# Differential attention: the join of two partial row sums on GpSimd replaced by accumulation on TensorE

## The chip, the cores and the metric

One Trainium2 chip, one of its cores. The metric is the device time of one execution, in microseconds (us), the median of several. Matrix products run on TensorE (PE in the profile; PEld is its weight load), elementwise work on VectorE (DVE), ScalarE (ACT) and GpSimd (POOL), and SyncE (SP) issues the DMAs.

## What is computed

A two-layer model on x of shape (2, 256, 48, 48). The change touches the first layer alone, a differential attention with 8 heads over N = 2304 positions, for a batch of 2:

```python
attn1 = softmax(einsum('bhnd,bhmd->bhnm', Q1, K1) * scale)
attn2 = softmax(einsum('bhnd,bhmd->bhnm', Q2, K2) * scale)
out = einsum('bhnm,bhmd->bhnd', attn1 - lam * attn2, V)
out = out / sqrt(mean(out * out) + EPS) * rms_scale * (1 - LAMBDA_INIT)
y = einsum('oc,bcn->bon', out_w, out)
```

Both softmaxes need, for each query, the sum of its exponentials over all 2304 keys. That sum is what the change is about. After this layer come a projection, a causal attention with a recurrence and a gate, and a routed FFN; they stay as they are.

## The kernel before

`differential_attention` handles 16 (batch, head) pairs. The queries of each are cut into 6 chunks of T = 384, so there are CHUNKS = 96 chunks. In a chunk the keys are 18 tiles g = 0 to 17 of 128 rows (STEPS = 18), taken in 6 batches of 3, and the instruction streams of all engines are laid out in 6 slots. The two softmaxes j = 0, 1 lie side by side: a tile of exponentials `probs` is 128 keys x 768, columns 0 to 383 for j = 0 and the rest for j = 1.

TensorE, in each slot, issues: six score matmuls (L398, fp32r, into a ring of 3 PSUM banks) alternating with three pairs of matmuls whose maximum is taken for a later chunk (L408, into two `max_ps` buffers), then six fp32 matmuls that apply the values to the `probs` of the batch before (L434, two tiles of 64 columns side by side in the array). In slot 4 (ROWS_AT) it also writes the row maxima (L420). In slot 1 (SUMS_AT) it ends with `sums` of the chunk before: for j = 0, 1 a 128x64 matrix of ones times a 128x384 half of `row_sum` (L444), which adds over the 128 partitions. An fp32 matmul shows as two records each of load and matmul.

ScalarE takes the exponentials (L506), the result (`take_out`, L520) and the sums (`take_sums`, L526). VectorE reduces each pair of `max_ps` (L586, three in a slot); each buffer is free for TensorE only when the reduction has read it (s_red).

The sum over the 18 tiles is split. VectorE takes tiles 3, 7, 11, 15 in three adds (`add_up`, L605), after its reductions in slots 1, 3 and 5; the third writes `sum_dve`. GpSimd takes the other 14 tiles in 13 adds (L658) into `run_pool`, and then a 14th instruction (L663) adds `run_pool` and `sum_dve` into `row_sum`. That last one waits for VectorE's third add (s_accd), for GpSimd's own last add (s_accp), and for TensorE's earlier `sums` to have read `row_sum` (s_ring). TensorE's `sums` waits for it (s_accp, L442). ScalarE may write the `probs` buffer of tile g only when the add that read tile g-9 is done (PBUF = 9).

From the sums the SP queue stores, reshapes and spreads the reciprocals by DMA (`invert_sums`, L349), VectorE inverts them in slot 2 (L609) and multiplies the result in slot 4 (L616). In slot 2 of every sixth chunk VectorE also scales the next head's values (L580). The loop of 12 chunks is unrolled and turned 8 times. The phase stands between whole-kernel blocks, so what it takes is added to the span.

Of the kernel before, what the change touches and what calls it, by code (L numbers as in the profile page):

```python
# [9 lines left out]
ALU = mybir.AluOpType  # L10
# [3 lines left out]
P = 128  # L14
# [4 lines left out]
T = 384  # L19
# [5 lines left out]
VD = 2 * HD  # L25
# [213 lines left out]
def differential_attention(nc, qk_hi, qk_lo, v_rows, lambdas, ident, row_sums, row_factors, o_rows):  # L239
# [10 lines left out]
    PBUF = 9  # L250
# [4 lines left out]
    SLOTS = 2 * STEPS + 3  # L255
# [2 lines left out]
    SCALE = HD ** -0.5  # L258
    on_dve = [g for g in range(STEPS) if g % 4 == 3]
    on_pool = [g for g in range(STEPS) if g not in on_dve]  # L260
    ND, NPOOL = len(on_dve) - 1, len(on_pool)
    add_after = {1: 1, 3: 2, 5: 3}

    def slot_of(q, g, j):
# [10 lines left out]
    def slot_of_sums(q):  # L275
        return SLOTS * (q + 1) + LEAD + 2 * BATCH * (SUMS_AT + 1)
# [7 lines left out]
    with ExitStack() as ctx:  # L284
        sb, ps, sem = tools(nc, ctx, "diff")
# [2 lines left out]
        vs = [sb(f"vs{i}", [P, NT, 2, VD]) for i in range(2)]  # L288
        probs = [sb(f"probs{i}", [P, 2 * T]) for i in range(PBUF)]
        run_pool = sb("run_pool", [P, 2 * T])  # L290
        row_sum = sb("row_sum", [P, 2 * T])
        run_dve = sb("run_dve", [P, 2 * T])
        sum_dve = sb("sum_dve", [P, 2 * T])
        maxes = [sb(f"maxes{i}", [P, 2 * SUB, NC // 2]) for i in range(2)]
# [30 lines left out]
        with nc.Block() as block:  # L325
# [60 lines left out]
            def _(pe):  # L386
                pe.sem_inc(s_ring, SLOTS)
                pe.sem_inc(s_pv, BATCH)
                pe.wait_ge(s_ones, 9)
                pe.wait_ge(s_ident, 1)  # L390

                def score(par, q, c, g, j):
# [46 lines left out]
                def sums(q, at, bank):  # L439

                    pe.wait_ge(s_taken, at + 1)
                    pe.wait_ge(s_accp, (q + 2) * NPOOL)  # L442
                    for j in range(2):
                        mm = pe.matmul(ring[bank][VD * j:VD * (j + 1), 0:T], ones[:], row_sum[:, j * T:(j + 1) * T],  # L444
                                       start=True, stop=True, tile_position=(0, VD * j))
                    mm.then_inc(s_ring, 1)

                def scores_and_pairs(score_of, pair_of):
# [98 lines left out]
            @block.vector  # L547
            def _(dve):
                dve.sem_inc(s_red, 2)
                dve.sem_inc(s_accd, ND)  # L550
                for par in range(2):
                    for j in range(2):
                        dve.memset(ks[par][j][ROWS:ROWS + 1, :].bitcast(F32), 1.0).then_inc(s_ones, 1)
                dve.memset(ones[:], 1.0).then_inc(s_ones, 1)
                dve.memset(neg_lam[:], 0.0).then_inc(s_ones, 1)

                dve.memset(out_ps[:, 0:T], 0.0).then_inc(s_ones, 1)
                dve.memset(out_sb[:], 0.0).then_inc(s_ones, 1)

                dve.wait_ge(s_const, 16)  # L560
                dve.tensor_copy(ident_r[:], ident_sb[:]).then_inc(s_ident, 1)

                def lambdas_ready():
                    dve.wait_ge(s_lamin, 16 * 4)
                    step = Chain(dve, s_lam)
                    for i in range(2):
                        ins = dve.tensor_tensor(lam_prod[:, i, :], lam_in[:, 2 * i, :], lam_in[:, 2 * i + 1, :], ALU.mult)
                    step.link(ins)
                    step.link(dve.tensor_reduce(lam_sum[:], lam_prod[:].rearrange("p i (h d) -> p i h d", d=HD),
                                                AX.X, ALU.add))  # L570
                    dve.wait_ge(s_lamexp, 1)
                    step.link(dve.tensor_tensor(lam_diff[:], lam_exp[:, 1, :], lam_exp[:, 0, :], ALU.subtract))
                    dve.wait_ge(s_ones, 9)
                    for b in range(B):
                        ins = dve.tensor_scalar(neg_lam[:, b * H0:(b + 1) * H0], lam_diff[:], -LAMBDA_INIT, None, ALU.add)
                    step.link(ins)

                def scale_values(par, n, loads):
                    dve.wait_ge(s_ld[par], loads)
                    dve.tensor_scalar(vs[par][:, :, 1, :], vs[par][:, :, 0, :], neg_lam[:, bass.ds(n, 1)],  # L580
                                      None, ALU.mult).then_inc(s_vs, 1)

                def max_pair(q, u, side):
                    dve.wait_ge(s_mx, q * PAIRS + u + 1)
                    row, h = u // (NC // 2), u % (NC // 2)
                    dve.tensor_reduce(maxes[side][:, row:row + 1, h], max_ps[u % 2][:, :, 0:T], AX.XY,  # L586
                                      ALU.max).then_inc(s_red, 1)

                def negate(q, side, first=False):

                    if not first:
                        dve.wait_ge(s_ring, slot_of_rows(q - 1) + 2 + SLOTS)
                    dve.wait_ge(s_red, q * PAIRS + PAIRS + 2)
                    dve.tensor_reduce(neg_max[:], maxes[side][:], AX.X, ALU.max, negate=True).then_inc(s_neg, 1)

                def add_up(q, i):
                    g = on_dve[i]
                    dve.wait_ge(s_taken, slot_of(q, g, 1) + 1 + BANKS)
                    dve.wait_ge(s_accd, (q + 1) * ND + i - 1)
                    if i == ND:  # L600

                        dve.wait_ge(s_accp, (q + 1) * NPOOL)
                    acc = probs[on_dve[0] % PBUF] if i == 1 else run_dve
                    to = sum_dve if i == ND else run_dve
                    dve.tensor_tensor(to[:], acc[:], probs[g % PBUF][:], ALU.add).then_inc(s_accd, 1)  # L605

                def invert(q):
                    dve.wait_ge(s_compact, (q + 2) * 16)
                    dve.reciprocal(compact_inv[:], compact[:]).then_inc(s_inv, 1)  # L609

                def normalise(q):

                    dve.wait_ge(s_recip, (q + 2) * 32)
                    dve.wait_ge(s_oev, q + 2)
                    dve.wait_ge(s_st_o, (q + 1) * 16 + 1)
                    dve.tensor_tensor(normed[:], out_sb[:], recip[:], ALU.mult).then_inc(s_norm, 1)  # L616

                for u in range(PAIRS):
                    max_pair(0, u, 0)
                negate(0, 0, first=True)  # L620
                lambdas_ready()
                scale_values(0, 0, LOADS * 16)
                for u in range(2 * BATCH):
                    max_pair(1, u, 1)
                with dve.Fori(0, HEADS // 2) as i:
                    for m in range(2 * NC):
                        q, par, c = i * (2 * NC) + m, m // NC, m % NC
                        for slot in range(BATCHES):
                            ahead, us = pairs_at(slot)
                            for u in us:  # L630
                                max_pair(q + ahead, u, (m + ahead) % 2)
                            if slot in add_after:
                                add_up(q, add_after[slot])
                            if slot == NEGATE_AT:
                                negate(q + 1, (m + 1) % 2)
                            if slot == COMPACT_AT:
                                invert(q - 1)
                                if c == NC - 1:
                                    scale_values(1 - par, i * 2 + par + 1, (i + 1 + par) * LOADS * 16)
                            if slot == NORMAL_AT:  # L640
                                normalise(q - 1)
                invert(CHUNKS - 1)
                normalise(CHUNKS - 1)

            @block.gpsimd
            def _(pool):

                pool.sem_inc(s_accp, NPOOL)
                pool.memset(row_sum[:], 1.0).then_inc(s_ones, 1)

                with pool.Fori(0, CHUNKS) as q:
                    for i, g in enumerate(on_pool):
                        if i == 0:
                            continue
                        pool.wait_ge(s_taken, slot_of(q, g, 1) + 1 + BANKS)
                        pool.wait_ge(s_accp, (q + 1) * NPOOL + i - 1)
                        acc = probs[on_pool[0] % PBUF] if i == 1 else run_pool
                        pool.tensor_tensor(run_pool[:], acc[:], probs[g % PBUF][:], ALU.add).then_inc(s_accp, 1)  # L658
                    pool.wait_ge(s_accd, (q + 2) * ND)
                    pool.wait_ge(s_accp, (q + 2) * NPOOL - 1)  # L660

                    pool.wait_ge(s_ring, slot_of_sums(q - 1) + 1 + SLOTS)
                    pool.tensor_tensor(row_sum[:], run_pool[:], sum_dve[:], ALU.add).then_inc(s_accp, 1)  # L663


def run_stages(eng, order, stage):
# [1547 lines left out]
```

## Time and profile before

| | us |
|---|---|
| median of 3 runs | 5614.09 |
| lowest and highest of them | 5601.72, 5615.48 |
| the profiled execution | 5616.61 |
| its span, first to last instruction | 5614.9 |
| differential attention, from its loop's start to its last sums | about 285 to 3141 |
| mean granted clock of TensorE, share of full speed | 0.962 |

| engine | busy us over the span |
|---|---|
| PE | 5223.9 |
| DVE | 3487.5 |
| POOL | 3064.7 |
| ACT | 2375.6 |

Busy time is the union of an engine's instructions. A timeline line gives start and duration in us, the engine, the source line, output <- inputs, the count merged in it, and in brackets the idle time before it with what ended it. The chain of waits that the page follows back from the last instruction reaches only into the last phase, so the phase in question is read from its own stretch.

### The profile page before, as it was taken

The numbers are of one execution on the slowest core, as the hardware profiler recorded it, in microseconds if no ns is written. First come the engines' busy times: TensorE is split into PE (matmuls) and PEld (weight loads), VectorE is DVE, ScalarE is ACT, GpSimd is POOL, SyncE is SP. The second block draws the span as 40 slices with busy tenths as digits, with TensorE's granted clock in tenths as the row PEclk, the third lists the DMA queues.
The fourth block names the chain that finished last, engine by engine and source line by source line (L and its number), as shares of the span: only waits on it lengthen the run. The fifth ranks groups of instructions, "written<-read, shape, count | busy, mean of one in ns | idle before, by whom it ended". The sixth has DMA issues, their size and how long they took to land. (4 is left out here: it accounts for less than half of the span.)

```text
span 5614.9 us, 83831 instructions
## 1 busy us (share of the span) xinstructions
PE 5223.9 (93%) x23692; PEld 3075.5 (55%) x23692; DVE 3487.5 (62%) x4368; ACT 2375.6 (42%) x5273; POOL 3064.7 (55%) x1603
## 2 busy tenths in 40 slices
PE   8799999999999999999999698799997998888799
PEld 4455555555555555555555344455654555555355
DVE  3477777777777777777776355554553445445384
ACT  3255555555555555555555222233332333333332
POOL 0089899998998999989999400355553000000000
PEclk9799999999999999999999788899998999999899
DMA  5611111111111111111111355421222000000101
GB/s 218 197 44 39 32 31 44 45 36 30 37 45 40 31 39 39 43 40 32 31 44 45 90 158 161 123 63 31 55 63 71 6 23 20 19 22 11 47 9 51
DMA packets 239461, 309.81 MB, mean 55 GB/s; under 512 B 86976, under 2 KB 221386, under 8 KB 231122
## 3 DMA queue, kind: packets, MB, share of 16 engines
q1 hardware_dynamic: 239060, 304.85, 19.7%
q8 instruction: 205, 3.36, 0.3%
q14 instruction: 196, 1.61, 0.1%
HBM read 190.69 MB, written 114.08 MB: 54 GB/s over the span
## 5 line engine op out<-in xcount | busy, mean ns | idle before, releaser
L658 POOL TENSOR_TENSOR diff_run_pool<-diff_run_pool,diff_probs 128x768 f32<-128x768 f32 x1152 | 2246.5, 1950 | 112.7 <-ACT diff_probs L506 23.9
L586 DVE TENSOR_REDUCE diff_maxes<-diff_max 128x1 f32<-128x768 f32 x1752 | 1571.1, 951 | 700.3 <-PE diff_max L408 699.4
L506 ACT ACTIVATE diff_probs<-diff_ring 128x384 f32<-128x384 f32 x3462 | 1398.0, 495 | 865.6 <-PE diff_ring L398 831.6
L434 PE MATMUL diff_out_ps<-diff_probs,diff_vs 128*64 128x384 f32 x6912 | 1251.8, 498 | 0.0
L398 PE MATMUL diff_ring<-diff_qs,diff_ks 97*128 97x384 f32 x3462 | 1075.1, 385 | 17.4 <-issue 10.1
L408 PE MATMUL diff_max<-diff_ks,diff_qs 96*128 96x384 f32 x3504 | 948.0, 352 | 40.8 <-DMA diff_vs<-v_rows 32.2
L398 PEld LDWEIGHTS diff_ring<-diff_qs,diff_ks 97*128 97x128 f32 x3462 | 606.1, 188 | 546.0 <-issue 356.1
L434 PEld LDWEIGHTS diff_out_ps<-diff_probs,diff_vs 128*64 128x64 f32 x6912 | 447.5, 137 | 545.4 <-issue 342.1
L408 PEld LDWEIGHTS diff_max<-diff_ks,diff_qs 96*128 96x128 f32 x3504 | 609.4, 192 | 87.0 <-issue 33.0
L2051 POOL MEMSET ffn_before<- 128x128 f32 x1 | 0.2, 205 | 987.8 <-POOLq L63 987.8
L1307 DVE TENSOR_REDUCE causal_maxes<-causal_max 128x1 f32<-128x384 f32 x522 | 281.1, 552 | 317.1 <-PE causal_max L1185 191.7
L1385 POOL TENSOR_TENSOR causal_run_sum<-causal_run_sum,causal_probs 128x768 f32<-128x768 f32 x180 | 330.6, 1837 | 159.3 <-ACT causal_probs L1278 159.3
L1278 ACT ACTIVATE causal_probs<-causal_scores 128x384 f32<-128x384 f32 x504 | 227.7, 489 | 409.9 <-PE causal_scores L1168 275.6
L663 POOL TENSOR_TENSOR diff_row_sum<-diff_run_pool,diff_sum_dve 128x768 f32<-128x768 f32 x96 | 176.6, 1840 | 145.2 <-DVE diff_sum_dve L605 119.9
L1184 PE MATMUL causal_max<-causal_ka,causal_qa 128*128 128x384 f32 x522 | 211.4, 405 | 40.2 <-DVE causal_ident_bf L1301 34.3
L1196 PE MATMUL causal_out_ps<-causal_probs,causal_vs 128*64 128x384 f32 x1008 | 217.4, 511 | 0.0
L658 POOL TENSOR_TENSOR diff_run_pool<-diff_probs 128x768 f32<-128x768 f32 x96 | 174.6, 1819 | 54.0 <-ACT diff_probs L506 46.4
L1167 PE MATMUL causal_scores<-causal_qa,causal_ka 128*128 128x384 f32 x504 | 195.9, 389 | 0.0
L977 POOL TENSOR_TENSOR mid_o_in<-mid_o_one,mid_o_two 128x1536 f32<-128x1536 f32 x12 | 41.2, 3431 | 261.8 <-DMA mid_o_two<-o_rows 225.6
L605 DVE TENSOR_TENSOR diff_run_dve<-diff_run_dve,diff_probs 128x768 f32<-128x768 f32 x96 | 182.5, 1901 | 0.0
L1184 PEld LDWEIGHTS causal_max<-causal_ka,causal_qa 128*128 128x128 f32 x522 | 100.7, 193 | 148.5 <-DVE causal_maxes L1307 86.2
L1185 PE MATMUL causal_max<-causal_kb,causal_qb 96*128 96x384 f32 x522 | 177.6, 340 | 0.0
(228 smaller groups left out, 6028.8 us busy)
## 6 DMA issues: line engine op xcount, KB each, us to landing
diff_qs<-qk_hi SPq DMA_DIRECT2D x68, 288.0 KB, 4.4
diff_ks<-qk_hi SPq DMA_DIRECT2D x68, 288.0 KB, 6.1
diff_recip<-row_factors SPq DMA_DIRECT2D x194, 96.0 KB, 2.8
o_rows<-diff_normed SPq DMA_DIRECT2D x97, 192.0 KB, 1.8
qk_hi<-proj_hi SPq DMA_DIRECT2D x12, 1536.0 KB, 5.8
qk_lo<-proj_lo SPq DMA_DIRECT2D x12, 1536.0 KB, 9.6
causal_qa<-qk_hi SPq DMA_DIRECT2D x120, 96.0 KB, 2.5
diff_qs<-qk_lo SPq DMA_DIRECT2D x34, 288.0 KB, 5.3
```

The costliest lines, as they stand in the source:

```text
L398: pe.matmul(ring[bank][:, 0:T], ks[par][j][:, g * P:(g + 1) * P], qs[par][j][:, c * T:(c + 1) * T], start=True, stop=True).then_inc(s_ring, 1)
L408: mm = pe.matmul(max_ps[u % 2][:, k, 0:T], qs[par][j][0:ROWS, c * T + s * P:c * T + (s + 1) * P], ks[par][j][0:ROWS, keys], start=True, st ...
L434: mm = pe.matmul(out_ps[VD * j:VD * (j + 1), 0:T], vs[par][:, g, j, :], probs[g % PBUF][:, j * T:(j + 1) * T], start=g == 0, stop=g == STE ...
L506: act.activation(probs[g % PBUF][:, j * T:(j + 1) * T], ring[bank][:, 0:T], ACT.Exp, scale=SCALE).then_inc(s_taken, 1)
L586: dve.tensor_reduce(maxes[side][:, row:row + 1, h], max_ps[u % 2][:, :, 0:T], AX.XY, ALU.max).then_inc(s_red, 1)
L658: pool.tensor_tensor(run_pool[:], acc[:], probs[g % PBUF][:], ALU.add).then_inc(s_accp, 1)
L1167: pe.matmul(to, ka[par][j][:, keys], qa[j][:, cols], start=True, stop=False)
L1184: pe.matmul(to, qa[j][:, queries], ka[par][j][:, keys], start=True, stop=False)
L1196: mm = pe.matmul(out_ps[DH * j:DH * (j + 1), 0:T], vs[z // NC][:, g, j, :], probs[(first[z] + g) % PBUF][:, j * T:(j + 1) * T], start=g == ...
L1278: act.activation(probs[at % PBUF][:, j * T:(j + 1) * T], scores[(2 * at + j) % BANKS][:, 0:T], ACT.Exp, scale=SCALE).then_inc(s_exp, 1)
L1307: dve.tensor_reduce(maxes[z % 2][:, j * SUB + s:j * SUB + s + 1, k], max_ps[at % BANKS][:, 0:T], AX.X, ALU.max).then_inc(s_red, 1)
L1385: pool.tensor_tensor(to[:], acc[:], probs[at % PBUF][:], ALU.add).then_inc(s_acc, 1)
```

## The change

GpSimd's add of `run_pool` and `sum_dve` goes. Its 13th add writes `sum_pool` instead of `run_pool`, and both `sum_pool` and `sum_dve` are multiplied by the ones on TensorE, accumulating in one bank: four matmuls where there were two. TensorE now waits for VectorE's third add too; the wait for the earlier `sums` moves to the last add of GpSimd and of VectorE. `sum_dve` is cleared once at the start.

```diff
-    ND, NPOOL = len(on_dve) - 1, len(on_pool)
+    ND, NPOOL = len(on_dve) - 1, len(on_pool) - 1
...
-        row_sum = sb("row_sum", [P, 2 * T])
+        sum_pool = sb("sum_pool", [P, 2 * T])
...
-                pe.wait_ge(s_ones, 9)
+                pe.wait_ge(s_ones, 10)
...
                     pe.wait_ge(s_accp, (q + 2) * NPOOL)
-                    for j in range(2):
-                        mm = pe.matmul(ring[bank][VD * j:VD * (j + 1), 0:T], ones[:], row_sum[:, j * T:(j + 1) * T],
-                                       start=True, stop=True, tile_position=(0, VD * j))
+                    pe.wait_ge(s_accd, (q + 2) * ND)
+                    for part in (sum_pool, sum_dve):
+                        for j in range(2):
+                            mm = pe.matmul(ring[bank][VD * j:VD * (j + 1), 0:T], ones[:], part[:, j * T:(j + 1) * T],
+                                           start=part is sum_pool, stop=part is sum_dve, tile_position=(0, VD * j))
...
                     if i == ND:
 
-                        dve.wait_ge(s_accp, (q + 1) * NPOOL)
+                        dve.wait_ge(s_ring, slot_of_sums(q - 1) + 1 + SLOTS)
...
-                pool.memset(row_sum[:], 1.0).then_inc(s_ones, 1)
+                pool.memset(sum_pool[:], 1.0).then_inc(s_ones, 1)
+                pool.memset(sum_dve[:], 0.0).then_inc(s_ones, 1)
...
-                        pool.tensor_tensor(run_pool[:], acc[:], probs[g % PBUF][:], ALU.add).then_inc(s_accp, 1)
-                    pool.wait_ge(s_accd, (q + 2) * ND)
-                    pool.wait_ge(s_accp, (q + 2) * NPOOL - 1)
-
-                    pool.wait_ge(s_ring, slot_of_sums(q - 1) + 1 + SLOTS)
-                    pool.tensor_tensor(row_sum[:], run_pool[:], sum_dve[:], ALU.add).then_inc(s_accp, 1)
+                        if i == NPOOL:
+
+                            pool.wait_ge(s_ring, slot_of_sums(q - 1) + 1 + SLOTS)
+                        to = sum_pool if i == NPOOL else run_pool
+                        pool.tensor_tensor(to[:], acc[:], probs[g % PBUF][:], ALU.add).then_inc(s_accp, 1)
```

## Rows read from the trace of the kernel before

**Rows 1.** The page: TensorE by slices; one costly group, busy, mean ns, idle before.

```profile
PE   8799999999999999999999698799997998888799
...
L408 PE MATMUL diff_max<-diff_ks,diff_qs 96*128 96x384 f32 x3504 | 948.0, 352 | 40.8 <-DMA diff_vs<-v_rows 32.2
```

**Rows 2.** Busy time by stretch: length, PE, PEld, DVE, ACT, POOL, clock, DMA, GB/s.

```profile
285.00:3141.00 2856.00, 2830.05 (x14774) 1683.86 (x14770) 2141.76 (x2317) 1551.57 (x3834) 2591.87 (x1341) 0.99 0.16 38
```

**Rows 3.** Waits from 285 to 3141: us in total, times, longest.

```profile
POOL diff_row_sum L663 <- DVE diff_sum_dve L605: 119.9, 72, 3.4
...
ACT diff_probs L506 <- POOL diff_run_pool L658: 31.3, 14, 2.2
...
PEld diff_max L408 <- DVE diff_maxes L586: 22.5, 65, 1.6
...
PE diff_ring L444 <- POOL diff_row_sum L663: 3.0, 1, 3.0
```

**Rows 4.** Timeline of TensorE around one `sums`, and one slot without it.

```profile
524.15 2.16 PE L434 MATMUL diff_out_ps<-diff_probs,diff_vs 128*64 128x384 f32 x12
526.14 0.81 PE L444 MATMUL diff_ring<-diff_row_sum,diff_ones 128*64 128x384 f32 x4
526.88 0.62 PE L398 MATMUL diff_ring<-diff_qs,diff_ks 97*128 97x384 f32 x2
...
529.46 2.16 PE L434 MATMUL diff_out_ps<-diff_probs,diff_vs 128*64 128x384 f32 x12
531.54 0.62 PE L398 MATMUL diff_ring<-diff_qs,diff_ks 97*128 97x384 f32 x2
```

**Rows 5.** Timeline of ScalarE, line 526, once a chunk: three pairs of neighbours.

```profile
292.06 0.49 ACT L526 ACTIVATE diff_sums<-diff_ring 128x384 f32<-128x384 f32 x1 [2.50 <-PE diff_ring L444]
321.65 0.49 ACT L526 ACTIVATE diff_sums<-diff_ring 128x384 f32<-128x384 f32 x1 [2.51 <-PE diff_ring L444]
...
527.00 0.49 ACT L526 ACTIVATE diff_sums<-diff_ring 128x384 f32<-128x384 f32 x1 [2.53 <-PE diff_ring L444]
556.20 0.49 ACT L526 ACTIVATE diff_sums<-diff_ring 128x384 f32<-128x384 f32 x1 [2.50 <-PE diff_ring L444]
...
1483.90 0.49 ACT L526 ACTIVATE diff_sums<-diff_ring 128x384 f32<-128x384 f32 x1 [2.52 <-PE diff_ring L444]
1513.36 0.49 ACT L526 ACTIVATE diff_sums<-diff_ring 128x384 f32<-128x384 f32 x1 [2.50 <-PE diff_ring L444]
```

**Rows 6.** Timeline of VectorE in those chunks: second add, then the next reductions.

```profile
300.22 2.44 DVE L605 TENSOR_TENSOR diff_run_dve<-diff_run_dve,diff_probs 128x768 f32<-128x768 f32 x1
...
302.66 2.67 DVE L586 TENSOR_REDUCE diff_maxes<-diff_max 128x1 f32<-128x768 f32 x3
...
535.16 1.11 DVE L605 TENSOR_TENSOR diff_run_dve<-diff_run_dve,diff_probs 128x768 f32<-128x768 f32 x1
...
537.22 2.69 DVE L586 TENSOR_REDUCE diff_maxes<-diff_max 128x1 f32<-128x768 f32 x3 [0.86 <-PE diff_max L408]
...
1492.05 2.33 DVE L605 TENSOR_TENSOR diff_run_dve<-diff_run_dve,diff_probs 128x768 f32<-128x768 f32 x1
...
1494.39 2.67 DVE L586 TENSOR_REDUCE diff_maxes<-diff_max 128x1 f32<-128x768 f32 x3
```

**Rows 7.** Timeline of GpSimd: adds that waited for ScalarE, and two joins.

```profile
298.11 10.24 POOL L658 TENSOR_TENSOR diff_run_pool<-diff_run_pool,diff_probs 128x768 f32<-128x768 f32 x5 [0.92 <-ACT diff_probs L506]
311.73 1.84 POOL L663 TENSOR_TENSOR diff_row_sum<-diff_run_pool,diff_sum_dve 128x768 f32<-128x768 f32 x1 [3.37 <-DVE diff_sum_dve L605]
...
1503.45 1.84 POOL L663 TENSOR_TENSOR diff_row_sum<-diff_run_pool,diff_sum_dve 128x768 f32<-128x768 f32 x1 [1.46 <-DVE diff_sum_dve L605]
```

**Rows 8.** Timeline of the last chunk: third add, join, sums.

```profile
3135.42 1.90 DVE L605 TENSOR_TENSOR diff_sum_dve<-diff_run_dve,diff_probs 128x768 f32<-128x768 f32 x1
...
3137.56 1.80 POOL L663 TENSOR_TENSOR diff_row_sum<-diff_run_pool,diff_sum_dve 128x768 f32<-128x768 f32 x1 [1.05 <-DVE diff_sum_dve L605]
...
3139.51 1.55 PE L444 MATMUL diff_ring<-diff_row_sum,diff_ones 128*64 128x384 f32 x4 [2.97 <-POOL diff_row_sum L663]
```

More of the change, by code:

```diff
@@ L572, in lambdas_ready @@
                     step.link(dve.tensor_tensor(lam_diff[:], lam_exp[:, 1, :], lam_exp[:, 0, :], ALU.subtract))
-                    dve.wait_ge(s_ones, 9)
+                    dve.wait_ge(s_ones, 10)
                     for b in range(B):
```

## The prediction

> **What bounds the kernel now.** I read four views, from coarse to fine. The page first: TensorE is at 9 tenths in the slices that belong to the differential attention [rows 1]. The stretch of that phase says it sharper: of 2856 us TensorE is busy 2830, at 0.99 of full clock, GpSimd 2592, VectorE 2142, ScalarE 1552 [rows 2]. GpSimd looks nearly as full, so the list of waits comes next, to see which of the two the others wait for [rows 3]. GpSimd's join L663 waited 120 us for VectorE's third add, in 72 chunks: slack, not pace. In the other direction TensorE waited for the join once, for 3.0 us, and ScalarE for GpSimd's adds 31 us in 14 places. A busy share made of modelled ends is not proof, so last the timeline of TensorE [rows 4]: from the first L434 matmul of a slot to the next slot's first score it takes 531.54 - 529.46 = 2.08 us, and in the slot with `sums` 526.88 - 524.15 = 2.73 us. Nothing stands between: TensorE works through its own list. What it issues is the time.
>
> One other thing moves the pace, and it is GpSimd's, through VectorE. The time between neighbouring `take_sums` is the length of a chunk [rows 5]. There are 96 such intervals. 52 are like 1513.36 - 1483.90 = 29.46 us (mean 29.44), 24 like 556.20 - 527.00 = 29.20, and 8, the first whole chunk of each turn of the loop, like 321.65 - 292.06 = 29.59 (mean 29.57). The rest are 4 of 30.0, 7 across a turn of the loop with a mean of 33.8, and a short last one. What differs is VectorE's second add, L605 [rows 6]. In the quick chunk it takes 1.11 us and the next reductions then have 0.86 us of idle before them. In the usual chunk it takes 2.33 us, the reductions begin with no idle ahead of them, and TensorE waits for a `max_ps` buffer: 65 such waits, 22.5 us in all, 0.35 each [rows 3]. In the slowest kind it takes 2.44 us.
>
> The add is long when GpSimd's add of the same kind is under way at its start. The Trainium skill, "SBUF — State Buffer", section "SBUF: two separate sides", says that VectorE with two SBUF inputs and GpSimd share a port pair as an exclusive lock, and whoever starts first holds it for the whole instruction. The durations 1.11, 2.33 and 2.44 agree. By that rule alone one would expect a gain here, since a GpSimd instruction goes; whether it is one is the question of the third part below.
>
> **The change part by part.**
>
> *Two more matmuls in `sums`.* The present pair costs 2.73 - 2.08 = 0.65 us of TensorE's list [rows 4]. The second pair has the same form, weights and length, and only accumulates, as L434 does; three such pairs of L434 with their tail fill the 2.08 us above, so at most 0.69 each. During it VectorE and ScalarE have nothing to give: ScalarE stands idle 2.5 us before it takes each `sums` [rows 5]. Nothing covers it, so the whole of it is on the path. It runs 97 times: 97 x 0.65 = +63.1 us. Bounds: the page's rows show no pair under 0.65 at full clock; the last pair, at half clock, took 1.55 with its tail [rows 8]. From below I cannot exclude that the array overlaps both pairs; then it is 0. I take 0.65, since the slot shows exactly this instruction.
>
> *The join goes.* 1.84 us of GpSimd per chunk, and its wait. It stands in slot 0, from 1503.45 in the usual chunk, beside reductions that do not slow [rows 7], one and a half slots ahead of the `sums` that reads it. TensorE never waited for it but in the last chunk. There, VectorE's third add ended at 3135.42 + 1.90 = 3137.3, and `sums` began at 3139.51 after 2.97 us idle [rows 8]. Without the join it can begin about 2.0 us sooner; but TensorE is then at half clock, so its second pair costs some 0.65 more than in the first part. Net -1.4 us.
>
> *GpSimd's place in time.* Now its first add of a chunk follows the join, and the join follows VectorE's third add, so GpSimd trails ScalarE by most of a slot and its adds run on without a gap. After the change it has 13 adds instead of 14 instructions in a chunk longer by 0.65, and need not stop for VectorE. At 2592/96 = 27.0 us a chunk less 1.84, it needs about 25.2 of 30. It catches up and then waits for ScalarE in every slot. That state exists in this trace: right after the loop's first chunk began, GpSimd was caught up and waited 0.92 us for ScalarE, at 298.11, ahead of five adds [rows 7]. The first of the five began at 298.11, so the second at about 300.0 (298.11 + 1.84 + a short gap), and VectorE's second add met it at 300.22, near its start, and took 2.44 us, the most of any [rows 6]. ScalarE's exponentials, GpSimd's start and VectorE's second add are then all tied to TensorE's slot 3, so this meeting repeats in every chunk. Hence I price every chunk like those first ones, plus the pair: the 52 usual chunks lose 29.57 - 29.44 = 0.13 each (6.8 us), the 24 quick ones 0.36 or so (8.6 us), the 8 nothing, the 11 longer ones 0.13 each (1.4 us). +16.8 us. Bounds: if the meeting is shifted the other way and every chunk is quick, it is 52 x 0.24 + 8 x 0.36 + 11 x 0.24 = 18.0 us of gain; if the add has to wait some 0.2 us longer than 2.44, another 19 us of loss. VectorE's third add, now 0.95 us or so while GpSimd stands, will meet one of GpSimd's adds too; the next reductions have 1.1 us of idle ahead of them, so I count nothing for it.
>
> *The waits.* TensorE's new wait for VectorE's third add is met long before: in the last chunk's pattern that add ends a few us after the last slot begins, and `sums` comes at the end of slot 1 of the next chunk. Behind it queue the next scores, so it would matter if it were late; only in the last chunk is it (counted). The waits of GpSimd's and VectorE's last adds for the earlier `sums` stand four slots after that `sums`. Nothing. `take_sums` on ScalarE, the four DMAs behind it on SP and VectorE's inversion in slot 2 start 0.65 us later, and so does slot 2 itself: no change. Should a lag arise, VectorE's in-order queue would stand at L609 and the reductions behind it would hold TensorE.
>
> *The extra memset.* One at the start, behind loads for which TensorE stood 32.2 us [rows 1]. Nothing.
>
> **Sum.** 63.1 + 16.8 - 1.4 = +78.5 us. Against the profiled execution, 5616.6, that is 5695.1; its span was 5614.9 and 1.7 us lie around it. It stands 2.5 us over the median of the runs shown, so against that median, 5614.1, it is 5692.6. I say 5693, 1.4% slower.
>
> **The rivals.**
>
> *Only the pair counts, or the phases fall well.* The relief of GpSimd brings what the port lock suggests, and VectorE's second add meets a gap. For it: 24 chunks of this trace ran so. Against it: they ran so with GpSimd trailing. With no change of phase 63.1 - 1.4 gives 5676; with every chunk quick a further 18 less, 5658.
>
> *The path gets worse elsewhere.* The 7 turns of the loop cost 33.8 - 29.44 = 4.4 us each over a usual chunk, 30.6 in all. TensorE's list per turn grows, and its idle moments come at other places. If each turn costs twice as much: 5693 + 31 = 5724.
>
> *The other side: faster.* The second pair hides in TensorE's pipeline, in slot 1 behind L434 and the first pair, and GpSimd's relief is all that is left. At no cost of the pair and every chunk quick: 5614 - 18 - 2 = 5594. It decides at a pair cost of (18 + 2)/97 = 0.21 us; the rows show 0.65 for its twin.
>
> *It does nothing:* pair and relief cancel, at a pair of about 0.2 us, 5614. It needs the same overlap.
>
> **How the numbers follow.** Forecast 0.61 (5682 to 5710), phases fall well 0.28 (5658 to 5682), worse elsewhere 0.07, faster 0.02, nothing 0.02. The range 5660 to 5715 leaves out the worse end, the two small cases and the edge of the good one. A difference under 0.3%, 17 us, can't be told from none in this kernel. Faster 0.02, same 0.02, slower 0.96.
>
> **What would show it.** Right: in the slot with `sums`, 3.4 us from the first L434 matmul to the next score; chunks of 30.2 us with little spread; L605's first two forms at a mean near 2.4 us; GpSimd's adds idle before them on ScalarE, over 200 us in sum; waits of L408's loads for VectorE in nearly all chunks. Wrong: an unchanged 2.7 us in that slot (the pair is free); chunks at 29.85 (phases fell well); new waits of TensorE for L605 or L658.

## The result, and the profile after

The changed kernel takes 5680.31 us, median of 4 runs (5673.34 to 5684.01), against 5611.66 of the kernel before on the same chip (5601.72 to 5615.48): 1.0124 times as long, 95% interval 1.0106 to 1.0141, 68.7 us more. The forecast was 78.5 us more. The profiled execution has a span of 5680.1 us against 5614.9, 65.2 more. Its mean granted clock is 0.965 against 0.962, so the clock does not account for the loss; at the turns of the loop it took some of it off, as shown below.

The diff adds lines: L444 is now L446, L526 is L528, L586 is L588, L605 is L607, and GpSimd's adds are L665. The list of waits from 280 us to the end of the phase answers to [rows 3]:

```profile
POOL diff_run_pool L665 <- ACT diff_probs L508: 450.5, 419, 3.1
...
PEld diff_max L408 <- DVE diff_maxes L588: 41.9, 112, 0.4
...
ACT diff_probs L508 <- POOL diff_run_pool L665: 35.1, 15, 2.4
...
PE diff_max L408 <- DVE diff_maxes L588: 13.9, 80, 0.2
```

GpSimd, which waited for ScalarE 19 times before, now waits for it 419 times. What it stands is no gain to any other engine: ScalarE waits for GpSimd 35.1 us where it was 31.3. TensorE's weight loads wait for VectorE's reductions 41.9 us instead of 22.5, its matmuls 13.9 us instead of 5.1, and there is no join left to wait for.

The timeline of TensorE over one `sums` and one slot without it answers to [rows 4]:

```profile
1501.66 2.16 PE L434 MATMUL diff_out_ps<-diff_probs,diff_vs 128*64 128x384 f32 x12
1503.74 0.62 PE L398 MATMUL diff_ring<-diff_qs,diff_ks 97*128 97x384 f32 x2
...
1506.31 2.16 PE L434 MATMUL diff_out_ps<-diff_probs,diff_vs 128*64 128x384 f32 x12
1508.30 0.81 PE L446 MATMUL diff_ring<-diff_sum_pool,diff_ones 128*64 128x384 f32 x4
1508.94 0.81 PE L446 MATMUL diff_ring<-diff_sum_dve,diff_ones 128*64 128x384 f32 x4
1509.69 0.62 PE L398 MATMUL diff_ring<-diff_qs,diff_ks 97*128 97x384 f32 x2
```

The slot without `sums` still takes 1503.74 - 1501.66 = 2.08 us. The one with it takes 1509.69 - 1506.31 = 3.38, 0.65 more than the 2.73 of before; the second pair starts 0.64 us after the first.

One chunk later `take_sums` follows at 1540.01 (timeline of ScalarE, answers to [rows 5]):

```profile
1509.81 0.49 ACT L528 ACTIVATE diff_sums<-diff_ring 128x384 f32<-128x384 f32 x1 [3.16 <-PE diff_ring L446]
...
1540.01 0.49 ACT L528 ACTIVATE diff_sums<-diff_ring 128x384 f32<-128x384 f32 x1 [3.15 <-PE diff_ring L446]
```

This is 30.20 us, and there are no longer two kinds of chunk: of the 96 intervals 80 lie between 30.20 and 30.25, 8 (the third of every turn of the loop) between 30.32 and 30.37, 7 cross a turn of the loop, one is the short last.

The timelines of VectorE, GpSimd and TensorE around slot 3 of this chunk show why no chunk is quick any more (answers to [rows 6, 7]):

```profile
1517.96 2.44 DVE L607 TENSOR_TENSOR diff_run_dve<-diff_run_dve,diff_probs 128x768 f32<-128x768 f32 x1
...
1520.40 2.67 DVE L588 TENSOR_REDUCE diff_maxes<-diff_max 128x1 f32<-128x768 f32 x3
```

```profile
1515.85 8.14 POOL L665 TENSOR_TENSOR diff_run_pool<-diff_run_pool,diff_probs 128x768 f32<-128x768 f32 x4 [0.90 <-ACT diff_probs L508]
```

```profile
1521.40 0.61 PE L408 MATMUL diff_max<-diff_ks,diff_qs 96*128 96x384 f32 x2 [0.18 <-DVE diff_maxes L588]
```

GpSimd waits 0.90 us for the exponentials of slot 3 and then runs four adds without a gap. VectorE's second add comes at 1517.96, just after the second of the four has begun, and takes 2.44 us. The reductions follow with no idle ahead of them, and TensorE stands 0.18 us for a `max_ps` buffer, with its weight loads held up as well.

### The profile page after: what moved, and what is told of

Same layout as the page of the kernel before. It is cut to its first block and busy times, and to the rows that moved or that the text cites. A ratio compares the mean times of both kernels' runs of the same rounds, so it can differ in the third digit from the quotient of the medians.

```text
span 5680.1 us, 84416 instructions
## 1 busy us (share of the span) xinstructions
PE 5285.3 (93%) x24080; PEld 3100.6 (55%) x24080; DVE 3639.8 (64%) x4368; ACT 2375.7 (42%) x5273; POOL 2868.7 (51%) x1508
## 5 line engine op out<-in xcount | busy, mean ns | idle before, releaser
L665 POOL TENSOR_TENSOR diff_run_pool<-diff_run_pool,diff_probs 128x768 f32<-128x768 f32 x1056 | 2040.3, 1932 | 424.9 <-ACT diff_probs L508 363.0
L588 DVE TENSOR_REDUCE diff_maxes<-diff_max 128x1 f32<-128x768 f32 x1752 | 1570.4, 950 | 617.2 <-PE diff_max L408 616.7
L665 POOL TENSOR_TENSOR diff_run_pool<-diff_probs 128x768 f32<-128x768 f32 x96 | 174.2, 1814 | 132.9 <-ACT diff_probs L508 132.9
L607 DVE TENSOR_TENSOR diff_run_dve<-diff_probs 128x768 f32<-128x768 f32 x96 | 233.5, 2432 | 0.0
L607 DVE TENSOR_TENSOR diff_run_dve<-diff_run_dve,diff_probs 128x768 f32<-128x768 f32 x96 | 232.4, 2420 | 0.0
L665 POOL TENSOR_TENSOR diff_sum_pool<-diff_run_pool,diff_probs 128x768 f32<-128x768 f32 x96 | 186.8, 1946 | 15.2 <-POOL diff_run_pool L665 15.2
```

What stands on the lines that cost most here:

```text
L665: pool.tensor_tensor(to[:], acc[:], probs[g % PBUF][:], ALU.add).then_inc(s_accp, 1)
```

## The experiments

The times are medians of 4 to 11 executions, but for one kernel that was executed once, beside the kernel before on the same chip (5612.31 us for the first four, 5614.02 for the rest). Between kernels of the two groups, medians alone can be off by that difference of 1.7 us.

### The pair alone

```diff
+        zeros = sb("zeros", [P, 2 * T])
...
-                    for j in range(2):
-                        mm = pe.matmul(..., ones[:], row_sum[:, j * T:(j + 1) * T], start=True, stop=True, ...)
+                    for part in (row_sum, zeros):
+                        for j in range(2):
+                            mm = pe.matmul(..., ones[:], part[:, j * T:(j + 1) * T],
+                                           start=part is row_sum, stop=part is zeros, ...)
```

`zeros` is cleared once at the start.

> The kernel before, its join on GpSimd kept, with a second pair of matmuls in sums that adds a tile of zeros in the same bank: the pair alone, nothing taken from GpSimd. Theory (the pair costs 0.65 us of TensorE per chunk, and the rest of the loss comes from GpSimd, freed of the join, meeting VectorE's second add): TensorE takes 3.38 us instead of 2.73 from the first value matmul to the next score in the slot with sums, and since GpSimd still trails, and VectorE's second add now comes 0.65 us later in GpSimd's row of adds, that add is no longer than 1.9 us; chunks of 29.85 us, 45 to 63 us slower than before, 6 to 25 us faster than the changed kernel. Rival (the join's removal costs and saves nothing): chunks of 30.1 to 30.2, the same time as the changed kernel within 5 us. Rival (the pair overlaps): no slower than before.

Measured: 5663.26 us, 1.0095 times before (1.0079 to 1.0110), 51.0 us slower. 64 of the 96 intervals are 29.82 to 29.85 us; the first of every turn is still 30.2, and two more of each turn 29.95 to 30.02. The timeline of VectorE and of GpSimd in one of them:

```profile
1509.07 1.68 DVE L607 TENSOR_TENSOR diff_run_dve<-diff_run_dve,diff_probs 128x768 f32<-128x768 f32 x1
...
1511.13 2.69 DVE L588 TENSOR_REDUCE diff_maxes<-diff_max 128x1 f32<-128x768 f32 x3 [0.29 <-PE diff_max L409]
```

```profile
1499.89 18.47 POOL L661 TENSOR_TENSOR diff_run_pool<-diff_run_pool,diff_probs 128x768 f32<-128x768 f32 x9
1520.19 1.84 POOL L666 TENSOR_TENSOR diff_row_sum<-diff_run_pool,diff_sum_dve 128x768 f32<-128x768 f32 x1 [1.84 <-DVE diff_sum_dve L607]
```

GpSimd still trails and its adds run on. VectorE's second add comes 0.65 us later among them, is shorter by as much (1.68 us instead of 2.33), and VectorE has 0.29 us of idle before the reductions. So the pair pays 0.65 in TensorE's list, and where the chunks were of the usual kind 0.24 of it comes back. The 29.85 expected holds. Both rivals fall: chunks of 30.1 to 30.2 did not come but for the first of each turn, the kernel is 17.1 us faster than the changed one, and the pair is not free.

### The join's removal alone

The changed kernel, with the loop over `part` cut to `sum_pool`:

```diff
-                    for part in (sum_pool, sum_dve):
+                    for part in (sum_pool,):
...
-                                           start=part is sum_pool, stop=part is sum_dve, tile_position=(0, VD * j))
+                                           start=True, stop=True, tile_position=(0, VD * j))
```

This kernel leaves VectorE's four tiles out of the row sums; VectorE still adds them up, and TensorE still waits for them. It is there for its time alone.

> The changed kernel with one pair in sums, over GpSimd's part alone (VectorE's four tiles are left out of the row sums): the join's removal alone. Theory: GpSimd catches up with ScalarE and is always in the way of VectorE's second add, which takes 2.44 us in nearly every chunk; chunks of 29.57 us, 5 to 17 us slower than before although an instruction has gone. Rival (relief of GpSimd and of the shared port helps): chunks of 29.2, 10 to 20 us faster than before. Rival (no effect): within 5 us of before.

Measured: 5628.35 us, 1.0031 times before (1.0019 to 1.0044), 16.0 us slower with one instruction of 1.84 us less per chunk. Chunks are 29.56 to 29.59 us, but for the third of each turn (29.7). Both rivals, a gain of 10 to 20 us and no effect, fall. The three adds of VectorE, with minimum, median and maximum in ns over all chunks:

```profile
L607 DVE TENSOR_TENSOR diff_run_dve<-diff_probs x96: 2421/2430/2440, 287.7 to 3128.7; 128x768 f32<-128x768 f32 x96
L607 DVE TENSOR_TENSOR diff_run_dve<-diff_run_dve,diff_probs x96: 2258/2430/2447, 297.6 to 3138.7; 128x768 f32<-128x768 f32 x96
L607 DVE TENSOR_TENSOR diff_sum_dve<-diff_run_dve,diff_probs x96: 946/1381/1396, 307.9 to 3148.9; 128x768 f32<-128x768 f32 x96
```

The same view of the changed kernel has medians of 2433, 2440 and 1385 ns. Together with the changed kernel and the one before, the two runs make a square: the pair costs 51.0 us with the join kept and 5680.31 - 5628.35 = 52.0 with it gone; the join's removal costs 16.0 us with one pair and 5680.31 - 5663.26 = 17.1 with two.

### GpSimd gives way, in the changed kernel

```diff
+                        if g == 13:
+                            pool.wait_ge(s_accd, (q + 1) * ND + 2)
```

> The changed kernel, where GpSimd's add of tile 13 waits until VectorE's second add is done. Theory: VectorE's second add never meets an add of GpSimd, takes 0.95 to 1.1 us, TensorE's wait of 0.35 us per chunk goes; chunks of 29.87 instead of 30.22, 28 to 36 us faster than the changed kernel, 32 to 40 us slower than before; what is left over before is the pair less what the usual chunks lost before. Rival (VectorE's long add is hidden, the loss is elsewhere): the changed kernel's time within 5 us.

Measured: 5654.92 us, 1.0075 times before (1.0062 to 1.0089), 42.6 us slower than before and 25.4 faster than the changed kernel; 28 to 36 faster and 32 to 40 slower than before were expected, so the size missed by a little. In the trace the 96 intervals sum to 2888.3 us instead of 2917.2, 28.9 less. VectorE's second add is 948 ns in the median (939 to 950), and the waits of TensorE's loads for reductions are nearly gone:

```profile
POOL diff_run_pool L667 <- DVE diff_run_dve L607: 127.3, 96, 1.4
...
PEld diff_max L408 <- DVE diff_maxes L588: 2.7, 16, 0.2
```

GpSimd stands 127 us for it, and TensorE does not wait for it: an added wait makes the kernel faster, because the engine that waits has time, and the reductions that were held up behind VectorE's add are what TensorE waits for. The rival, a loss elsewhere, falls.

### GpSimd gives way, in the kernel before

```diff
+                        if g == 10:
+                            pool.wait_ge(s_accd, (q + 1) * ND + 2)
```

> The kernel before, where GpSimd's add of tile 10 waits until VectorE's second add is done. Theory: all chunks become like the quick ones, 29.2 us with VectorE's second add at 0.95 to 1.1 us; 14 to 18 us faster than before, 0.3%. Rival: GpSimd, 27 us busy of 29.4, can't afford the wait, its join comes late, ScalarE waits for probs buffers, and the chunk grows beyond 29.6.

Measured: 5597.54 us, 0.9972 times before (0.9960 to 0.9985), 14.8 us faster. Chunks of 29.18 to 29.23 but for the third of each turn (29.3). VectorE in one of them:

```profile
1510.81 1.13 DVE L605 TENSOR_TENSOR diff_run_dve<-diff_run_dve,diff_probs 128x768 f32<-128x768 f32 x1
...
1512.87 2.69 DVE L586 TENSOR_REDUCE diff_maxes<-diff_max 128x1 f32<-128x768 f32 x3 [0.84 <-PE diff_max L408]
```

So even the kernel in which GpSimd is 27 us busy of 29 can afford the wait. The rival falls. This run also answers a question that the second add alone leaves open. In the quick chunks of the kernel before VectorE's first add is short too, 0.95 us against 2.14 in the usual ones. Here the first add takes 2.45 us in the median, and the chunks are 29.2 us all the same. So it is the second add that sets the pace, not the first.

### The same wait, too late

```diff
-                        if g == 10:
+                        if g == 13:
```

> The kernel before, with the same wait for VectorE's second add put at GpSimd's add of tile 13 instead of 10. Theory: in the usual chunk VectorE's second add meets GpSimd's add of tile 12, which is under way then, so a wait ahead of 13 comes too late: second add 2.3 us, chunks of 29.44. Rival (any wait that slows GpSimd moves the phases and helps): chunks of 29.2.

Measured: 5604.77 us, from one execution. It has both kinds of chunk, as the kernel before: 29.42 to 29.45 after the first of every turn, and in four of the eight turns 29.2 from the middle on. The theory had no quick ones; but 52 chunks of the usual kind are left, as many as in the kernel before. The second add of one of these:

```profile
417.55 2.30 DVE L605 TENSOR_TENSOR diff_run_dve<-diff_run_dve,diff_probs 128x768 f32<-128x768 f32 x1
```

There the wait comes too late: the add of GpSimd that VectorE meets is the one of tile 12, ahead of the wait. The first chunk of each turn became quick (29.2 instead of 29.57), since there the add that was met is that of tile 13, the one behind the wait. The rival, that any wait of GpSimd helps, falls for the usual chunks by their lengths; the single time decides nothing.

### The sums in fp32r, with the join kept

The kernel with the wait at tile 10, and in it:

```diff
-        ones = sb("ones", [P, VD])
+        ones = [sb(f"ones{j}", [P, P], F32R) for j in range(2)]
...
-        row_sum = sb("row_sum", [P, 2 * T])
+        row_sum = sb("row_sum", [P, 2 * T], F32R)
...
-                        mm = pe.matmul(ring[bank][VD * j:VD * (j + 1), 0:T], ones[:], row_sum[:, j * T:(j + 1) * T],
-                                       start=True, stop=True, tile_position=(0, VD * j))
+                        mm = pe.matmul(ring[bank][:, 0:T], ones[j][:], row_sum[:, j * T:(j + 1) * T],
+                                       start=j == 0, stop=j == 1)
```

> The kernel before with GpSimd giving way at tile 10, and sums in fp32r: row_sum is written as fp32r, and each half is multiplied by a 128x128 matrix that has ones in its 64 columns and zeros in the others, both accumulating in one bank. Theory (TensorE's list is the time, so sums is worth just what it takes there): such a matmul costs about 0.21 us, as the twelve score and maximum matmuls of a slot that take 2.56 us do, so sums falls from 0.65 to 0.43 us; chunks of 28.99 instead of 29.21, 18 to 24 us faster than the same kernel with fp32 sums, 32 to 40 us faster than before. Rival (the end of the value matmuls or the change of tile form costs a fixed time, of the 0.65 us only a part is the matmuls): gain under 10 us.

Measured: 5587.54 us, 0.9950 times before (0.9938 to 0.9962), 26.5 us faster: the fastest kernel of this study. Against the same kernel with fp32 sums it is 10.0 us by the medians, 11.7 by what each gained on its kernel before, where 18 to 24 was expected (and 32 to 40 against before). TensorE's timeline around `sums`:

```profile
1524.39 2.16 PE L434 MATMUL diff_out_ps<-diff_probs,diff_vs 128*64 128x384 f32 x12
1526.48 0.62 PE L444 MATMUL diff_ring<-diff_row_sum,diff_ones 128*128 128x384 f32 x2
1526.94 0.51 PE L398 MATMUL diff_ring<-diff_qs,diff_ks 97*128 97x384 f32 x2
```

From the first value matmul to the next score it is 2.55 us instead of 2.73, so the pair costs 0.47, not the 0.43 I took from the mean of a slot; the chunks are 29.05 instead of 29.21, 0.16 less rather than 0.22. The direction holds, but the price of the pair in fp32r was set too low. In the two traces the 88 whole chunks come to 12.8 us less. The rival, a fixed time in the 0.65 us and a gain under 10 us, is not excluded by the time: what the 0.04 us over 0.43 are is not shown.

### The sums in fp32r, with the join given up

> The changed kernel with GpSimd giving way at tile 13, and its four matmuls in sums in fp32r in the same way. Theory: 4 x 0.21 = 0.85 us instead of 1.29; chunks of 29.39 instead of 29.84, 40 to 46 us faster than that kernel in fp32, within 8 us of the kernel before and about 40 us slower than the join kept with sums in fp32r: giving up the join costs TensorE time in any type, and what it frees on GpSimd is worth nothing. Rival (GpSimd's relief pays once its meeting with VectorE is out of the way): faster than the join kept.

The edit is the same on `sum_pool` and `sum_dve`, in the changed kernel with the wait at tile 13. Measured: 5605.27 us, 0.9985 times before (0.9976 to 0.9993), 8.7 us faster, just outside the 8 us expected, and 49.7 faster than with fp32 sums, where 40 to 46 was. Most chunks are 29.38 to 29.42 us, as expected. Against the join kept it is 17.7 us slower, not 40: 0.35 us per chunk stand, about 31 us over 88 chunks, but its turns of the loop took 232.0 us in sum and not 238.6, and the last interval 20.3 and not 26.0. The last is the join's own: at the end of the kernel with the join TensorE stands 2.9 us for it. The turns are taken up below. The rival, that the relief pays once the meeting is out of the way, falls: giving up the join is still slower.

## Why the prediction was right, and where it missed

The direction held, and so did the two mechanisms that the forecast was made of. The size was 9.8 us too high against the medians, 13.3 against the trace. By parts, with the intervals between neighbouring `take_sums` in both traces:

| part | predicted us | measured us |
|---|---|---|
| 88 whole chunks within the turns | +73.1 | +71.6 |
| 7 intervals across a turn of the loop | +5.5 | -0.8 |
| last interval, with the last pair | -0.8 | -2.7 |
| up to the first `take_sums` | +0.7 | -1.3 |
| after the last `take_sums` | 0 | -1.5 |
| sum | +78.5 | +65.3 |

**The pair** at 0.65 us, uncovered: right. 3.38 us against 2.73 in the slot, and 0.64 from pair to pair. The experiment with zeros shows what the forecast did not have as a case of its own: with the join kept this price comes to 51 us and not 63, since in the kernel before 0.24 us of every usual chunk was a stall that a later second add takes away.

**GpSimd's place in time**, +16.8 us: right in kind and in size. It was read from the one kind of chunk in the old trace in which GpSimd was not behind, 29.57 us, and 29.57 + 0.65 = 30.22 is what 80 of 96 intervals show. The removal alone measured +16.0 and +17.1 us. How the add grows is the same in every trace in which the two meet: a second add of VectorE that begins up to 1.5 us after an add of GpSimd ends 2.62 to 2.65 us after that add began, 0.81 to 0.82 us after it ended, no matter when VectorE's began; with no add of GpSimd under way it takes 0.95 us. GpSimd's own add is not stretched by it and takes its 1.82 us. This agrees with the exclusive port lock that the Trainium skill tells of ("SBUF — State Buffer", section "SBUF: two separate sides"). A gain from one GpSimd instruction less, which that rule might have led one to expect, did not come: what counted was which instruction is met and how early in it, not how many there are.

**The turns of the loop** are the step that missed most, by 6.3 us. I priced each as one more usual chunk, 0.78 us more. What a turn takes over the chunks around it, seven turns together, was 30.6 us in the trace of before and 24.3 in that of the change. The granted clock of each turn splits this. Two turns of the kernel before and two of the changed one (columns as in [rows 2]):

```profile
977.12:1008.80 31.68, 29.33 (x155) 17.48 (x156) 23.61 (x26) 16.28 (x41) 29.52 (x16) 1.00 0.05 15
1331.43:1365.96 34.53, 32.27 (x155) 18.89 (x156) 23.17 (x25) 16.49 (x40) 31.14 (x17) 0.90 0.06 15
```

```profile
988.38:1020.91 32.53, 30.26 (x159) 17.77 (x160) 25.44 (x25) 16.26 (x40) 24.98 (x13) 1.00 0.05 15
1353.48:1388.80 35.32, 33.08 (x159) 19.22 (x160) 25.49 (x25) 16.46 (x40) 24.95 (x13) 0.90 0.05 14
```

At a clock of 1.00 a turn takes 31.57 and 31.67 us before and 32.53 to 32.80 in four turns after: about 1.04 us more, so the turns did get dearer, by 7.3 us for seven, near the forecast. But in five of the seven turns of before TensorE ran for a part at the lower of its two levels, 1.2 GHz (mean clock 0.87 to 0.95, 33.2 to 37.9 us each), and in only three of seven after (0.90 to 0.95, 34.1 to 35.7 us). That is worth some 8.1 us, the other way. I had left the clock out. What lets it fall in one turn and not in the next is not shown: TensorE stands 3.7 us in the slowest turn of before, but 1.7 to 2.6 us in the other thirteen, and the slow ones among these do not stand longer. As no kernel was profiled twice, it is also open whether the change has a part in it. The same split holds for the fp32r kernels: with the join kept one turn of seven was at full clock, with the join given up three.

**The last chunk** missed by 1.9 us. I let `sums` begin when VectorE's third add ended, with TensorE at half clock. Instead the idle went altogether:

```profile
3204.17 2.16 PE L434 MATMUL diff_out_ps<-diff_probs,diff_vs 128*64 128x384 f32 x12
...
3205.21 0.95 DVE L607 TENSOR_TENSOR diff_sum_dve<-diff_run_dve,diff_probs 128x768 f32<-128x768 f32 x1
...
3206.30 0.87 PE L446 MATMUL diff_ring<-diff_sum_pool,diff_ones 128*64 128x384 f32 x4
...
3206.97 0.84 PE L446 MATMUL diff_ring<-diff_sum_dve,diff_ones 128*64 128x384 f32 x4
```

The third add met no add of GpSimd, took 0.95 us instead of 1.90 [rows 8], and was done before the value matmuls were. In the trace of before TensorE stood 2.97 us and its granted clock was 0.50 when `sums` came; here it never stopped, the clock was 1.00, and the two pairs take 0.87 and 0.84 us, not 1.55.

**Before the first and after the last** `take_sums` 3.5 us are missing that nothing in the change explains. In the profiles of the nine kernels the first one lies between 289.5 and 292.8 us, and what follows the last one between 2467.9 and 2476.0, so it is of the size of scatter.

**The waits** moved and added cost nothing, as said: TensorE's L446 waits neither for L607 nor for L665 anywhere in the trace. VectorE's third add grew to 1.38 us and was covered by idle.

**The rivals.** Phases that fall well were what the pair alone showed, with GpSimd still trailing; with the join gone they did not fall well. No overlap of the pairs showed. The turns did not get twice as dear, as the worse end had it.

## What to carry to other kernels

When one engine's list is the time, an instruction moved onto it costs its full length, less what it happens to cover of an idle moment there, and one taken from an engine with slack is worth nothing by itself; here 0.65 us of TensorE was paid for 1.84 us of GpSimd. Before counting such a relief as neutral, ask where the relieved engine's work will now fall: when two engines block each other, it matters when their instructions meet, and an engine that gets ahead may run into the one that has no time. A wait on the engine with slack can be the cure, as the 14.8 us won in the kernel before show, if it stands ahead of the instruction that is actually met.

## What I had not expected of the hardware

The kernel before had two steady rhythms, 29.44 and 29.21 us per chunk, with the same instructions; in four of its eight turns it changed from the first to the second in the middle, and stayed there to the end of the turn. Moving VectorE's second add by 0.65 us took away the stall of the usual chunks with no wait added (the pair alone: 29.84 us, which is 29.2 and the pair). And VectorE's blocked add shows no idle time: the 1.5 us that it stands are in its own duration, 2.44 us instead of 0.95. A matmul in fp32 of 64 columns by 384 is dear: the pair of them takes 0.65 us, while two in fp32r with all 128 columns, half of them zeros, take 0.47.
